# One block for the fold of the butterfly weights and the first feed-forward layer

### Which function is being tuned?

```
x = x + attention(layernorm(x), ctx; Wq, Wk, Wv, Wo, bo)          # 2048 x 256, 8 heads of 64
x = x + ffn(layernorm(x))                                         # the part that is changed
x = x + attention(layernorm(x), ctx; ...)
x = x + two gated local-attention layers(layernorm(x))

def ffn(h):
    h = h @ W_exp + b_exp                                         # 256 -> 1024
    h = butterfly(h, up_weights)                                  # 10 stages of 2x2 mixes
    h = gelu(h + up_bias)
    h = butterfly(h, down_weights)                                # 10 stages
    return h @ W_con + b_con + down_bias                          # 1024 -> 256

def butterfly(y, weights):                                        # stage s pairs i with i ^ 2**s
    for s, w in enumerate(weights):
        a, b = the two halves of each pair
        y = (w00 * a + w01 * b, w10 * a + w11 * b)
```

### Which lines change?

The middle stage and the feed-forward layer become one block with no barrier between them. The first chunk's mean, centring, squares and root move into the end of the attention. In the new block the expansion's fold comes first, with ScalarE's scaled tiles held in PSUM. Its result goes from TensorE's transposes straight into leading (`head`, ScalarE) and trailing parts (`tail`, VectorE). The contraction's fold is done by ScalarE (`scale_own`) and GpSimd (`join`: one scaling and one addition) beside the first up products, and the contraction products stand ahead of the last up tile of chunk 1 and after it. GpSimd also splits the inputs; ScalarE writes the gelu over its PSUM tile and casts the leading part from there. In the load stage the factors of the six spread stages lie on different partitions of one cleared tile, and two wide products a fold replace twelve.

```diff
+def stage_row(st):
+
+    return P - (P >> st)
...
+        hot = s.sb("hot", [P, 2, P])
+        pairs = s.sb("pairs", [P, 2, sum(stage_columns(SPREAD - 1))])
...
+            sp.wait_ge(cleared, 1)
             for d, w in enumerate((up_w, down_w)):
                 for st in range(SPREAD):
                     count = P // 2 >> st
                     at, size = stage_columns(st)
-                    sp.dma_start(pairs[0:count, d, at:at + size].rearrange("h (t e) -> h t e", t=HT0),
+                    row = stage_row(st)
+                    sp.dma_start(pairs[row:row + count, d, at:at + size].rearrange("h (t e) -> h t e", t=HT0),
...
-                for st in range(SPREAD):
-                    count = P // 2 >> st
-                    at, size = stage_columns(st)
-                    factors = pairs[0:count, d, at:at + size].rearrange("h (n j) -> h n j", j=2)
-                    bank, col, n = stage_bank(st)
-                    if st in (0, SPREAD - 1):
-                        bank_free((DOWN_W if d else UP_W) + bank)
+                for bank, lo, hi in ((0, 0, stage_columns(SPREAD - 1)[0]), (1, stage_columns(SPREAD - 1)[0], sum(stage_columns(SPREAD - 1)))):
+                    bank_free((DOWN_W if d else UP_W) + bank)
+                    factors = pairs[:, d, lo:hi].rearrange("h (n j) -> h n j", j=2)
                     for j in range(2):
-                        last = pe.matmul(ring[:, bank, col:col + n], hot[0:count, st, j, :], factors[:, :, j],
-                                         start=j == 0, stop=j == 1)
-                    if st >= SPREAD - 2:
-                        last.then_inc(ring_full, 1)
+                        last = pe.matmul(ring[:, bank, 0:(hi - lo) // 2], hot[:, j, :], factors[:, :, j], start=j == 0, stop=j == 1)
+                    last.then_inc(ring_full, 1)
...
+            dve.memset(pairs[:, :, :], 0.0).then_inc(cleared, 1)
...
+    ends = [("out", c, m, 0) for c in range(TAIL) for m in range(DT)]
+    if lead:
+        ends[DT:DT] = [(kind, 0, 0, 0) for kind in ("lead_mean", "lead_centre", "lead_square")]
+        ends[DT + 4:DT + 4] = [(kind, 0, 0, 0) for kind in ("lead_variance", "lead_root")]
...
+                if kind in ("lead_mean", "lead_variance"):
+                    if kind == "lead_variance":
+                        pe.wait_ge(lead_squared, 1)
+                    for k in range(DT):
+                        if kind == "lead_mean":
+                            pe.wait_ge(av_copied, CHUNKS)
+                            pe.wait_ge(added, k + 1)
+                        rows = resid[:, k, 0:CH] if kind == "lead_mean" else psum_p[:, 0, k, :]
+                        last = pe.matmul(av[:, :], ones_mean[:, :], rows, start=k == 0, stop=k == DT - 1)
+                    last.then_inc(lead_mean if kind == "lead_mean" else lead_var, 1)
...
+def feed_forward_phase(nc, a, ident, hn, lead_rstd, b_up, b_out, o_dram, o_w, fold, resid, ones_mean, eps, *next_weights):
...
+        o = s.over("o", g_at + 4 * HT0 * CH, [P, PAIRS, 2 * CH], F32)
+        own_rows = s.over("own_rows", g_at + 12 * HT0 * CH + 20 * CH, [P, 4, D], F32)
+        other_rows = s.over("other_rows", g_at + 12 * HT0 * CH + 20 * CH + 16 * D, [P, 2, D], F32)
...
+        exp_t = s.over("exp_t", g_at + 8 * HT0 * CH, [P, HT0, WD], F32)
...
+        hid = s.ps("hid", [P, 4, CH])
+        ps = s.ps("ps", [P, 2, CH])
...
+        NORMS = [1, 2, 3] + list(range(LATE))
...
+        up_items = [(st, t) for st in range(WITHIN, STAGES) for t in range(HT0)]
+        down_items = [(st, t) for st in reversed(range(WITHIN, STAGES)) for t in range(HT0)]
...
         def _(pe):
+            def turn(n):
+                half, k = divmod(n, 2)
+                pe.wait_ge(combined, len(up_items))
+                for j in range(4):
+                    last = pe.transpose(hid[:, n, j * P:(j + 1) * P], exp_t[:, 4 * half + j, k * P:(k + 1) * P], ident[:, :])
+                last.then_inc(turned, 1)
...
             def up(c):
                 pe.wait_ge(x_split, c + 1)
...
+                    n = c * HT0 + j
+                    if c == 0 and j == 2:
+                        out_product(1, 1)
+                    if c == 0 and j == 5:
+                        mean(2)
+                    if c == 1 and j == 2:
+                        variance(2)
+                    if c == 1 and j == 7:
+                        contraction(0)
+                        contraction(1)
...
+                        mean(FIRST + c - 2)
+                    if n < 4:
+                        pe.wait_ge(up_split, max(2, n + 1))
+                    else:
+                        pe.wait_ge(g_split, n - 3)
...
+            def contraction(i):
+                if i == 0:
+                    pe.wait_ge(joined, len(down_items))
+                    pe.wait_ge(added, LEFT)
+                if i >= 2:
+                    pe.wait_ge(w_split, i - 1)
+                for j in range(2):
+                    t = 2 * i + j
+                    last = pe.matmul(ps[:, i % 2, j * D:(j + 1) * D], fold.within_t[:, t, :], con[1][:, t, :], start=True, stop=True)
+                last.then_inc(w_made, 1)
...
+            mean(0)
+            out_product(0, 0)
+            out_product(0, 1)
+            variance(0)
+            mean(1)
+            out_product(1, 0)
+            for n in range(4):
+                turn(n)
+            variance(1)
             up(0)
             for c in range(1, NCH):
                 up(c)
+                if c == 1:
+                    contraction(2)
+                    contraction(3)
                 down(c - 1)
...
         @block.scalar
         def _(act):
...
+            def head(n):
+                half, k = divmod(n, 2)
+                act.wait_ge(turned, n + 1)
+                act.activation(up_w[0][:, k, half * CH:(half + 1) * CH], hid[:, n, :], ACT.Copy).then_inc(up_led, 1)
+
+            def keep(i):
+                st, t = up_items[i]
+                if i >= 4:
+                    act.wait_ge(combined, max(i - 3, i // HT0 * HT0))
+                act.activation(hid[:, i % 4, 0:WD], up_ends(st)[0][:, t, :], ACT.Copy, scale=fold.factors(0, st, t)[0]).then_inc(kept, 1)
+
+            def scale_own(i):
+                st, t = down_items[i]
+                if i == 0:
+                    act.wait_ge(con_in, 16)
+                if i >= 4:
+                    act.wait_ge(joined, max(i - 3, i // HT0 * HT0))
+                act.activation(own_rows[:, i % 4, :], down_ends(st)[0][:, t, :], ACT.Copy, scale=fold.factors(1, st, t)[0]).then_inc(scaled, 1)
...
+            def gelu(n):
...
+                act.activation(hid[:, n % 4, :], hid[:, n % 4, :], ACT.Gelu, bias=b_up[:, j:j + 1]).then_inc(gelued, 1)
+                if c >= 2:
+                    act.wait_ge(out_done, LEFT + DT * (c - 1))
+                if n == HT0:
+                    act.wait_ge(out_done, LEFT)
+                act.wait_ge(gelued, n + 1)
+                act.activation(g[0][:, c % 2, j, :], hid[:, n % 4, :], ACT.Copy).then_inc(g_led, 1)
...
+            def lead(i):
+                if i == 0:
+                    act.wait_ge(var_done, FIRST)
+                act.wait_ge(w_made, i + 1)
+                act.activation(down_w[0][:, 2 * i:2 * i + 2, :].rearrange("p t d -> p (t d)"), ps[:, i % 2, :], ACT.Copy).then_inc(w_led, 1)
+
+            for i in range(len(up_items)):
+                keep(i)
+                if i == 5:
+                    square(0)
+                if i >= 4 * 4:
+                    scale_own(i - 4 * 4)
+            root(0)
+            square(1)
+            for n in range(4):
+                head(n)
+            root(1)
+            for i in range(HT0, HT0 + 4):
+                scale_own(i)
+            for j in range(HT0):
+                gelu(j)
+                if j >= 4:
+                    scale_own(HT0 + j)
+            square(2)
+            for i in range(2 * HT0, 2 * HT0 + 2):
+                scale_own(i)
+            for j in range(HT0):
+                gelu(HT0 + j)
+                if j < 4:
+                    scale_own(2 * HT0 + 2 + j)
+                if j == 4:
+                    scale_own(3 * HT0 - 2)
+                    scale_own(3 * HT0 - 1)
+                if j == 6:
+                    lead(0)
+                    lead(1)
+            lead(2)
+            lead(3)
+            root(2)
+            for n in range(2 * HT0, NCH * HT0):
+                c, j = divmod(n, HT0)
+                gelu(n)
+                if j == 5:
+                    square(FIRST + c - 2)
+                if j == HT0 - 1:
+                    root(FIRST + c - 2)
+            square(FIRST + NCH - 2)
+            root(FIRST + NCH - 2)
...
+            def combine(i):
+                st, t = up_items[i]
+                src, dst = up_ends(st)
+                dve.wait_ge(kept, i + 1)
+                if i >= HT0:
+                    dve.wait_ge(combined, i // HT0 * HT0)
```

(261 more changed lines are left out.)

204 lines of the change are left out of this document (28 added, 176 removed).

### What did one profiled run look like?

One profiled execution on the slowest core, in us unless ns is written; L12 is line 12 of the kernel. 1 busy time (PEld: TensorE's weight loads), 2 busy tenths in 40 slices (PEclk: granted clock), 3 DMA queues, 4 the chain that ended last, 5 costly groups with the idle time before them and its releaser, 6 DMA issues. The chain is left out here.

```text
span 2255.3 us, 29870 instructions
## 1 busy us (share of the span) xinstructions
PE 2068.5 (92%) x10498; PEld 1117.8 (50%) x10498; DVE 1328.2 (59%) x2575; ACT 996.1 (44%) x1666; POOL 1373.1 (61%) x753
## 2 busy tenths in 40 slices
PE   7899999999977989999999997789898988989986
PEld 4344444454436744444445443455555555555544
DVE  4576667666367556666667634555546365554633
ACT  2445444544443334544454441454454545444441
POOL 3189999999810008999999983663534646353421
PEclk8999999999988999999999999799999999999998
DMA  6000000000111000000000014310102012010102
GB/s 160 10 1 10 11 6 11 10 11 10 52 56 29 1 10 1 10 10 6 10 10 10 6 37 167 103 38 20 38 19 84 25 48 69 20 37 19 38 1 75
DMA packets 58908, 72.62 MB, mean 32 GB/s; under 512 B 22435, under 2 KB 33752, under 8 KB 58264
## 3 DMA queue, kind: packets, MB, share of 16 engines
q1 hardware_dynamic: 53436, 68.23, 10.1%
q10 hardware_dynamic: 5340, 2.69, 0.4%
HBM read 41.40 MB, written 12.58 MB: 24 GB/s over the span
## 5 line engine op out<-in xcount | busy, mean ns | idle before, releaser
L707 POOL TENSOR_TENSOR att_psum_p<-att_probs,att_psum_p 128x1024 f32<-128x1024 f32 (+1 forms) x342 | 811.4, 2372 | 63.1 <-ACT att_probs L769 20.7
L822 DVE TENSOR_REDUCE att_mx<-att_ring 128x1 f32<-128x400 f32 (+1 forms) x1024 | 522.2, 568 | 260.9 <-PE att_ring L914 258.8
L769 ACT ACTIVATE att_probs<-att_st 128x1024 f32<-128x1024 f32 (+1 forms) x416 | 416.6, 1023 | 332.1 <-PE att_st L946 241.1
L968 PE MATMUL att_av<-att_probs,att_v 128*64 128x512 f32 (+1 forms) x1664 | 401.7, 607 | 0.0
L2015 POOL TENSOR_TENSOR l_raw<-l_raw,l_rden 128x512 f32<-128x512 f32 x128 | 132.8, 1039 | 254.6 <-DVE l_rden L1973 254.5
L914 PE MATMUL att_ring<-att_k_hi,att_q_hi 64*128 64x400 f32 (+1 forms) x1024 | 268.8, 406 | 11.3 <-DVE att_kd L805 5.6
L914 PEld LDWEIGHTS att_ring<-att_k_hi,att_q_hi 64*128 64x128 f32 x1024 | 145.5, 184 | 184.4 <-DVE att_mx L822 106.5
L946 PE MATMUL att_st<-att_q_hi,att_kd_hi 64*128 64x512 f32 (+1 forms) x832 | 198.6, 425 | 2.2 <-ACT att_v L761 1.4
L968 PEld LDWEIGHTS att_av<-att_probs,att_v 128*64 128x64 f32 (+1 forms) x1664 | 103.1, 137 | 193.5 <-issue 167.2
L1862 ACT ACTIVATE l_raw<-l_raw,l_low 128x256 f32<-128x256 f32 x256 | 127.9, 500 | 124.4 <-DVE l_low L1965 123.5
L946 PE MATMUL att_st<-att_q_lo,att_kd_hi 64*128 64x512 f32 (+1 forms) x832 | 181.7, 392 | 0.0
(11 more groups left out here) (250 smaller groups left out, 3410.3 us busy)
## 6 DMA issues: line engine op xcount, KB each, us to landing
l_t_sin<-l_raw SPq DMA_DIRECT2D x256, 64.0 KB, 2.0
o_scratch<-att_o_sb SPq DMA_DIRECT2D x32, 256.0 KB, 2.4
all_table<-in_c_rotary_dram SPq DMA_DIRECT2D x8, 1024.0 KB, 5.7
all_wqkv<-in_L_ffn_wqkv_dram SPq DMA_DIRECT2D x2, 1536.0 KB, 9.2
l_w<-in_L_ffn_w_dram SPq DMA_DIRECT2D x2, 1364.0 KB, 6.9
load_xin<-in_x_dram SPq DMA_DIRECT2D x4, 512.0 KB, 8.2
ctx_hn<-o_scratch SPq DMA_DIRECT2D x8, 256.0 KB, 5.0
mid_o<-o_scratch SPq DMA_DIRECT2D x2, 1024.0 KB, 8.2
```

Of the source, the lines that this page charges most:

```text
L707: pool.tensor_tensor(psum_p[0:rows, g % 2, :, :], probs[0:rows, n % PBUFS, :, :], a[0:rows], ALU.add).then_inc(summed, 1)
L769: act.activation(probs[0:rows, n % PBUFS, :, :], st[0:rows, n % 2, :, :], ACT.Exp, scale=DH ** -0.5).then_inc(exped, 1)
L822: dve.reduce_max(mx[:, g % 2, 4 * h + u, t:t + 1], ring[:, (r + h) % RINGS, 0:MCOLS[t][1]], AX.X).then_inc(ring_read, 1)
L968: last = pe.matmul(av[halves[h], :], v[0:rows, kt, cols], probs[0:rows, n % PBUFS, h, :], start=kt == 0, stop=kt == KT - 1)
```

### How long did it take before?

| what | value |
|---|---|
| median of 3 runs (2255.81 to 2260.4) | 2260.09 us |
| profiled execution, its span | 2258.1 us, 2255.3 us |
| busy share of the span: PE, DVE, ACT, POOL | 92%, 59%, 44%, 61% |
| 627.3 to 688 us (60.7): PE, DVE, ACT, POOL busy | 36.67, 48.09, 30.73, 9.71 us |
| 700 to 880 us (180): PE, DVE, ACT, POOL busy | 169.85, 109.66, 63.16, 38.93 us |
| first down product on TensorE, at | 719.7 us |
| one combine of 128x257 in a row of 8 (3.30 us) | 0.41 us |
| one reciprocal of 128x512 on VectorE | 3.35 us |
| one gelu of 128x512, one copy of 128x512 from PSUM, on ScalarE | 0.69, 0.60 us |
| GpSimd: multiply, cast, subtract of 128x1024 | 2.39, 1.05, 2.38 us |

### Faster or slower?

Run time went down by 0.88%.

The changed kernel takes 2238.3 us (median of 4 runs, 2235.04 to 2241.57) against 2258.3 us before (median of 4): a ratio of 0.9912, 95% interval 0.9892 to 0.9932, 20.0 us less. The profiled execution has a span of 2233.2 us against 2255.3, 22.1 us less; that execution was the fastest of the changed kernel's four.

The account below looks back on a forecast made before the run. From the first attention's end to the first expansion product a serial chain, no engine, was taken as the bound. First down product 19 us sooner, load stage 4 us less, 3 us taken off: 20 us, giving 2240 us, range 2226 to 2253.

Parts of the forecast that it names:

- The block begins some 4 us later: Start of the merged block: about 632 us instead of 628.18, since the attention now holds a mean and a variance.
- Fold of the expansion, transposes and splits: Start of the block: fold 21 us, transposes, heads and tails 6 more, so the first up product comes at about 659.
- GpSimd's fold ends last: Contraction's fold beside the up products: GpSimd is what ends last, its fold ending near 690 us.
- A join takes about 1.2 us: Contraction's fold on GpSimd: half a 0.61 us cast, half a 1.28 us tensor operation, plus hand-over; 24 take 29 us.
- The 3 us of waits: GpSimd's contraction fold: 3 us of waits included in the time from the first join to the fold's end near 690.
- the forecast 19: First down product of the feed-forward layer: starts near 700 us instead of 719.7, 19 us less.
- Contraction products, copies and trailing parts: Between the end of GpSimd's fold and the first down product: 9 to 10 us.
- The load stage saves 4 us: Load stage: wide matmuls replace 5.88 and 8.97 us, GpSimd's 2.85 us wait goes, first expansion begins sooner; 4 us less.
- the count of 24 matmuls that become four: Load stage: 24 matmuls per fold were to become four wide ones.
- 3 us are lost at a lower clock and to late input chunks: Deduction from the gain: 3 us taken off for TensorE at its lower clock and for late x chunks.
- The rival way to a slower kernel: Joins of 2.5 us each, fold ending 31 us later, kernel about 2271 us; slower was given 0.04.

### Why was the prediction right, and which steps of it were off?

The prediction was 2240 us and the kernel takes 2238.3. The main cause of the gain is that 16 tiles of up products and gelus run while the contraction's weights are still being folded. With ScalarE doing its part of the fold first, so that only four up tiles ran beside it, and with the rest of the change in place, the kernel took 2255.45 us, 17.2 us more. In its trace the block needed 91.4 us to the first down product instead of 76.2, so the whole gain of the block against the two stages before (91.5) was gone. Some of the 17.2 us is not the overlap, as in that trace the block also started 3.9 us later. The new load stage alone made the old kernel 3.6 us faster. Against the 2257.05 us of 19 runs of the old kernel the change gains 18.8 us; that 17.2 and 3.6 add up to 20.8 is within what the runs vary.

- *The block begins some 4 us later, because the attention holds a mean and a variance more.* About right: in the traces the attention starts 6.0 us sooner and the block only 2.3 us, so 3.7 us are given back. With the new load stage alone, and no mean or variance in the attention, 1.8 us were given back, so only a part of the 3.7 is theirs.
- *Fold of the expansion, transposes and splits: first up product 27 us into the block.* Right: 26.4 us (625.89 to 652.32).
- *GpSimd's fold ends last.* Right: TensorE waits 6.11 us for its last join, and without the scaling pass of the joins the first down product came 14.3 us sooner within the block.
- *A join takes about 1.2 us: half of a 512-wide cast of 0.61 us, half of a 512-wide operation of 1.28 us, and the hand-over.* This step failed. The scaling of 128x256 by a factor per partition took 0.92 us, three times the half cast; the addition took 0.73, a little over its half. A join steps by 1.72 us, so 24 of them cost some 12 us more than forecast. The 3 us of waits that the sum added did not come: from its first addition on GpSimd went from one operation to the next. The fold ended 66.7 us into the block instead of 58, which is why the first down product came 11.6 us sooner, net of the load stage's 6.0, instead of the forecast 19.
- *Contraction products, copies and trailing parts: 9 to 10 us.* Right: 9.4 us (692.65 to 702.09).
- *The load stage saves 4 us.* Right in size: 3.6 us measured alone, with an interval of 0.5 to 5.4, though in that trace only 1.5 us of it are left at the second attention. In the changed kernel the attention started 6.0 us sooner, at a lower clock (0.83 instead of 1.00 between 55 and 60 us), and its first softmax tile came 4.5 us sooner. In the count of 24 matmuls that become four, 24 is the trace's number and four the code's; in the trace 24 became 8.
- *3 us are lost at a lower clock and to late input chunks.* This did not come where it was looked for: no input chunk was late enough to stop TensorE for more than 0.7 us, and from the first down product to the second attention the time is the same (78.9 us before, 78.5 after). The unchanged code behind it took 4.0 us less in this execution; over the six traces it took 1451 to 1464 us. The terms that missed lie on opposite sides, so it is partly luck that the sum came out closer than its terms.

The rival way to a slower kernel, joins of 2.5 us and 2271 us in all, came true in part: a join's price rose, by 0.5 us instead of 1.3. The Trainium skill (GPSIMD Engine Reference, 4.1 Engine selection) puts elementwise work on VectorE rather than on GpSimd. Here the same fold put back on VectorE shortened the way from the block's start to the first down product by 8.6 us, but the kernel's time, 2237.18 us, could not be told from 2238.3.

### What carries over to other kernels?

When a serial preparation is moved beside the work that needs its first half, take the gain from when its *last* step ends and not from when the first work starts: here the start moved by 44 us and the gain of the stage was 15. Price an operation on GpSimd from a row of the same operation; half of a one-input cast was a poor stand-in for a scaling by a factor per partition. And after a local gain look at the granted clock of the next stretch: in the five executions with the shorter load stage the attention started 4.5 to 6.0 us sooner, but ran at 0.50 to 0.83 of the full clock between 55 and 60 us instead of 1.00, and its first softmax tile came only 1.8 to 4.5 us sooner.

### What did the runs show of the hardware?

- GpSimd's scaling of 128x256 by a factor per partition, with one input tile, took 0.923 us, more than its addition of two tiles, 0.730. Operations with two input tiles grow with the size: 2.37 us at 1024 columns and 0.73 at 256 is 2.1 ns a column. The Trainium skill (GPSIMD Engine Reference, 3.1 Elementwise — side-by-side cycle accounting) gives 4497 ns for an addition of two inputs at 2048 columns, 2.2 ns each. The trace agrees with it. The Trainium skill (GPSIMD Engine Reference, 4.1 Engine selection) calls one-input operations on GpSimd roughly line-rate. The cast, 1.04 us at 1024 columns, may be that; the scaling, slower here than the addition of two tiles, is not, and the measurement decides.
- VectorE's fold of tiles that all lie in SBUF waits for GpSimd, and the one with its scaled tile in PSUM does not. The tile views of the old kernel's fold, of the changed one, and of the fold put back on VectorE (count, then min/median/max ns):

```profile
L1262 DVE SCALAR_TENSOR_TENSOR mid_con<-mid_con,fold_big,mid_tmp x24: 379/476/2568, 660.0 to 687.3; 128x256 f32<-128x256 f32 x24
```

```profile
L1432 DVE SCALAR_TENSOR_TENSOR ffn_exp_t<-fold_exp_u,fold_big,ffn_hid x16: 470/481/484, 626.4 to 645.6; 128x257 f32<-128x257 f32 x16
```

```profile
L1467 DVE SCALAR_TENSOR_TENSOR ffn_con<-ffn_con,fold_big,ffn_own_rows x24: 382/476/2583, 645.2 to 691.2; 128x256 f32<-128x256 f32 x24
```

  The longest, 2.57 and 2.58 us, are about as long as one operation of GpSimd of 2.4 us; in the changed kernel none of the 16 passed 0.484 us, though GpSimd was joining from 640.53 us on. A small addition of two SBUF tiles shows the same: it took 0.17 us in the kernel before, with GpSimd idle, and 1.58 us in the changed one, ending with GpSimd's multiply:

```profile
647.15 1.58 DVE L1470 TENSOR_TENSOR bf_b_up<-ffn_exp_t,fold_upb 128x8 f32<-128x8 f32 x1
```

```profile
646.35 2.36 POOL L1534 TENSOR_TENSOR ctx_hn<-ctx_hn,bf_w_up 128x1024 f32<-128x1024 f32 x1
```

  The Trainium skill (SBUF — State Buffer, SBUF: two separate sides) says that an operation of VectorE with two SBUF inputs and one of GpSimd that reads SBUF lock each other out for a whole instruction. The traces agree, for VectorE's side.
- With the shorter load stage TensorE's granted clock between 55 and 60 us fell from 1.00 (2.4 GHz) to 0.83 in the changed kernel and to between 0.50 (1.2 GHz) and 0.80 in the four variants. Between 45 and 55 us TensorE had been busy for 8.35 us in the kernel before, and for 4.68 to 6.04 us with the shorter load stage. In two of the faster variants (the joins' scaling left out, and the fold put back on VectorE) the gated layers ran at 0.98 instead of 1.00. What sets this from one execution to the next stays open; it wasn't tried.
